# Input side of a Mamba kernel: own buffers, new slots, two accumulating DMA levels and four matmuls per sum

## The edit

The list of TensorE does the next-but-one chunk's x projection and convolution in slots 5 to 10 (before: 7 to the next chunk's 0), z in slots 0 and 1, the output projection in slot 2. The copies `xb`, `t3` and the convolution's result `cv` get buffers of their own, and `square` writes to one of its own and runs a chunk earlier. The bias of dt comes through a constant row of the matmul, so `softplus_in` has 4 instructions of 512 columns for 8 of 256. The DMAs that add eighths are gone, and `n_sum` has 4 matmuls (LEFT) for 2. ScalarE's list is in another order. Cut to this:

```diff
-LEFT = 2
+LEFT = 4
-        tmp3 = sb("tmp3", [P, ET * (TC + TAPS - 1)])
-        xb = tmp3[:, :].rearrange("p (e t) -> p e t", e=ET)
-        t3 = tmp3[:, 0:ET * TC].rearrange("p (e t) -> p e t", e=ET)
+        xb = sb("xb", [P, ET, TC + TAPS - 1])
+        t3_ = sb("t3", [P, ET, TC])
+        t3 = t3_[:]
+        cv = sb("cv", [P, ET, TC])
 # ACT: softplus_in
-                    for e in range(2):
-                        et = 2 * i + e
-                        bias = prm[c // NC][:, P_DTB + et:P_DTB + et + 1]
-                        act.activation(t1[:, et, :], pp[j % 2][:, e, :], ACT.Abs, bias=bias)
-                        last = act.activation(dl[q][:, et, :], pp[j % 2][:, e, :], ACT.Relu, bias=bias)
-                    last.then_inc(s["proj_read"], 1)
+                    act.activation(t1[:, 2 * i:2 * i + 2, :], pp[j % 2][:], ACT.Abs)
+                    act.activation(dl[q][:, 2 * i:2 * i + 2, :], pp[j % 2][:], ACT.Relu).then_inc(s["proj_read"], 1)
 # ACT: items, in order
-            items = [("front", conv_out(1)),
-                     ("own", exps(1, 0, N)),
-                     ("own", z_silu(0)),
+                square(2, 2)
+                x_norm(2, 2)
+
+            items = [("own", z_silu(0)),
                      ("own", z_silu(1)),
+                     ("front", xc_silu),
+                     ("own", exp_ln),
+                     ("own", exps(1, 0, 10)),
+                     ("front", dbc_copy),
+                     ("own", exps(1, 10, N)),
                      ("back", seed(2)),
-                     ("back", keep_xc),
-                     ("front", xc_silu),
-                     ("pre", square),
-                     ("own", exp_ln),
-                     ("front", dbc_copy),
-                     ("pre", x_norm),
+                     ("own", set_next_diag),
+                     ("front", softplus_in),
+                     ("pre", xnT_scale),
                      ("own", exps(2, 0, 8)),
-                     ("front", softplus_in),
+                     ("front", softplus_ln),
                      ("back", seed(3)),
-                     ("own", exps(2, 8, 12)),
-                     ("front", softplus_ln),
-                     ("own", exps(2, 12, N)),
-                     ("pre", xnT_scale),
-                     ("own", exps(3, 0, 8)),
-                     ("own", seed(0)),
-                     ("own", set_next_diag),
+                     ("own", exps(2, 8, N)),
                      ("pre", halo_front),
                      ("pre", xb_copy(0)),
-                     ("own", exps(3, 8, N)),
+                     ("pre", xb_copy(1)),
+                     ("pre", halo_keep),
+                     ("own", keep_xc),
+                     ("own", exps(3, 0, 4)),
+                     ("pre", conv_out(0)),
+                     ("own", seed(0)),
+                     ("own", exps(3, 4, N)),
+                     ("pre", conv_out(1)),
                      ("front", ut_copy(0)),
                      ("front", ut_copy(1)),
                      ("front", exps(0, 0, 4)),
-                     ("pre", xb_copy(1)),
-                     ("pre", halo_keep),
                      ("front", ut_copy(2)),
-                     ("front", exps(0, 4, 10)),
+                     ("own", seed(1)),
+                     ("front", exps(0, 4, 8)),
                      ("front", ut_copy(3)),
-                     ("own", seed(1)),
-                     ("front", exps(0, 10, 13)),
+                     ("front", exps(0, 8, 12)),
                      ("front", mid_copy),
-                     ("front", exps(0, 13, N)),
-                     ("pre", conv_out(0))]
+                     ("front", exps(0, 12, N)),
+                     ("far", square),
+                     ("far", x_norm)]
 # PE: n_sum
-                    pe.wait_ge(s["eighths_added"], 16 * (ET * g + et + 1))
+                    pe.wait_ge(s["quarters_added"], 16 * (ET * g + et + 1))
 # PE: items by slot
-            items = [(0, "front", conv(3)),
-                     (0, "back", n_sum(1)),
-                     (2, "own", z_part(0)),
-                     (3, "own", z_part(1)),
+            items = [(0, "back", n_sum(1)),
+                     (0, "own", z_part(0)),
+                     (1, "own", z_part(1)),
+                     (2, "late", out_proj(0)),
+                     (2, "late", out_proj(1)),
+                     (3, "front", x_proj),
                      (4, "back", n_sum(2)),
-                     (4, "front", x_proj),
-                     (5, "late", out_proj(0)),
-                     (5, "front", dt_proj),
-                     (6, "late", out_proj(1)),
-                     (7, "pre", x_transpose),
+                     (4, "front", dt_proj),
+                     (5, "pre", x_transpose),
+                     (6, "pre", x_part(0)),
+                     (7, "pre", x_part(1)),
+                     (7, "pre", conv(0)),
                      (8, "back", n_sum(3)),
+                     (8, "pre", conv(1)),
                      (9, "front", b_transpose),
-                     (10, "pre", x_part(0)),
+                     (9, "pre", conv(2)),
+                     (10, "pre", conv(3)),
                      (11, "front", u_block(0)),
                      (12, "front", u_block(1)),
                      (12, "own", n_sum(0)),
-                     (13, "pre", x_part(1)),
                      (13, "front", u_block(2)),
                      (14, "front", u_block(3)),
-                     (14, "pre", conv(0)),
-                     (15, "front", mid_state),
-                     (15, "pre", conv(1)),
-                     (15, "pre", conv(2))]
+                     (15, "front", mid_state)]
 # DVE: items by slot
                      (3, "own", zero_carry),
+                     (4, "late", residual),
                      (5, "back", gate(2)),
-                     (7, "late", residual),
-                     (7, "front", softplus_sum),
-                     (8, "front", correction),
-                     (9, "front", step_size),
+                     (6, "front", softplus_sum),
+                     (7, "front", correction),
+                     (8, "front", step_size),
                      (9, "back", gate(3)),
 # POOL: items by slot
-            items = [(1, "back", add_eighths(2)),
-                     (3, "back", add_quarters(3)),
-                     (5, "back", add_eighths(3)),
+            items = [(3, "back", add_quarters(3)),
                      (7, "own", add_quarters(0)),
-                     (9, "own", add_eighths(0)),
                      (11, "own", add_quarters(1)),
-                     (13, "own", add_eighths(1)),
                      (15, "own", add_quarters(2))]
```

More of the change, by code:

```diff
@@ L53 @@
 DBC = 96
-B_ROW, DT_ROW, C_ROW = 32, 64, 80
+B_ROW, C_ROW, DT_ROW = 32, 48, 64
 PAD = 32
@@ L65 @@
 P_CB = P_CW + ET * TAPS
-P_DTB = P_CB + ET
-P_DP = P_DTB + ET
+P_ONE = P_CB + ET
+P_DP = P_ONE + 1
 P_ALL = P_DP + ET
@@ L99, in unit, with at, job @@
     return divmod(u, NB)
[L102 to L134, removed]
+JOBS_IN = {"z": 0, "xp": 2, "dt": 3, "xt": 5, "x": 6, "conv": 8, "u": 10}
+FRONT_0 = {"xt": 0, "x": 1, "conv": 3, "xp": 5, "dt": 6, "u": 8}
+FRONT_1 = {"xt": 12, "x": 13, "conv": 15}
+FRONT = 17
+def at(kind, k, i=0):
+    if k == 0 and kind in FRONT_0:
+        return FRONT_0[kind] + i
+    if k == 1 and kind in FRONT_1:
+        return FRONT_1[kind] + i
+    m = k - {"z": 0, "xp": 1, "dt": 1, "u": 1, "xt": 2, "x": 2, "conv": 2}[kind]
+    gone = 5 if m == GC - 2 and kind == "u" or m == GC - 1 else 0
+    return FRONT + JOBS * m + JOBS_IN[kind] + i - gone
+def job(kind, g, k, i=0):
+    return JOBS * g + (at(kind, k, i) - JOBS * k)
 def build_mamba(nc, ins, seq):
@@ L160, in build_mamba @@
         zcol = sb("zcol", [P, 1])
-        xk = sb("xk", [P, TC])
+        xk = sb("xk", [P, 2, TC])
+        squares = sb("squares", [P, D])
         ssq = sb("ssq", [P, TJ])
@@ L234, in chunks @@
             return run
-        AHEAD = {"own": 0, "front": 1, "pre": 2, "back": -1, "late": -2}
+        AHEAD = {"own": 0, "front": 1, "pre": 2, "far": 3, "back": -1, "late": -2}
         def there(kind, c):
@@ L290, in store_c @@
                 q = c % 2
-                sp.wait_ge(s["proj_read"], job_xp(g) + 1)
+                sp.wait_ge(s["proj_read"], job("xp", g, c) + 1)
                 take_waits(sp, s["waited_sp"])
@@ L362, in front @@
             def front(g, c):
-                sp.wait_ge(s["proj_done"], job_xt(0, 0) + 1)
+                sp.wait_ge(s["proj_done"], job("xt", 0, 0) + 1)
                 start_x(1)
@@ L410, in set_next_diag @@
                 if c == NC - 2:
-                    act.wait_ge(s["proj_done"], job_conv(NC - 1, NC - 1, 1) + 1)
+                    act.wait_ge(s["proj_done"], job("conv", NC - 1, NC - 1, 1) + 1)
                     set_diag(1)
@@ L421, in f @@
                         act.wait_ge(s["sum_open"], 1)
-                    if et == ET - 1:
```

(132 more changed lines are left out.)

42 lines of the change are left out of this document (16 added, 26 removed).

## What the kernel has to compute

```python
xz = einsum('bld,ed->ble', rmsnorm(x, w), in_w);  xb, z = split(xz, 2)
xb = silu(causal_conv(xb, cw, 4 taps) + cb)
delta, Bm, Cm = split(xb @ xp_w.T)                 # 16, 16, 16 columns
delta = softplus(delta @ dtw.T + dtb)
dA = exp(delta[..., None] * -exp(a_log));  mi = delta[..., None] * Bm[:, :, None, :] * xb[..., None]
v = 0.6 * v + mi;  h = dA * h + v;  y = sum_n(h * C)      # step by step in time
out = ((y + dp * xb) * silu(z)) @ ow.T;  x = x + out
```

## Baseline

| what | value |
|---|---|
| median of 3 runs | 2723.3 us (2721.56 to 2725.22) |
| the profiled execution: its time, its span | 2718.49 us, 2716.7 us |
| PE (TensorE), DVE (VectorE), ACT (ScalarE), POOL busy | 84%, 71%, 66%, 70% of the span |
| from 1200 to 1800 us: PE, DVE, ACT, POOL busy | 531.98, 476.34, 456.51, 474.62 of 600 us |
| the same stretch: granted TensorE clock, DMA share | 0.95, 0.84 |
| one copy of a projection's result, 128x512 (L469 ACT) | 597 ns |
| one pass over a chunk, 128x1024 (L538, L545, L505 ACT) | 1057 ns |
| ACT_TABLE_LOAD | 1283 ns, two a chunk |
| DMAs that add halves, quarters, eighths | 1024, 512, 256 KB; 128 of each |

### Its profile

The page is one execution under the profiler, slowest core; times in us unless marked ns, Lnnn a source line. Parts: engine busy times, 40 slices in busy tenths (PEclk is TensorE's granted clock), DMA queues, the critical chain, the costliest instruction groups (busy, mean ns, idle before and its releaser), DMA issues. The chain is left out here.

```text
span 2716.7 us, 35616 instructions
## 1 busy us (share of the span) xinstructions
PE 2268.7 (84%) x10344; PEld 1306.0 (48%) x10344; DVE 1915.5 (71%) x3026; ACT 1796.5 (66%) x4082; POOL 1913.9 (70%) x1039
## 2 busy tenths in 40 slices
PE   6888888888888888888888888888888874439994
PEld 3444444444444444544444444444444433426662
DVE  1777777787777778777777777777777783562222
ACT  5777777777777778777777777777777752202223
POOL 0677777777777777777777777777777781017773
PEclk7889999999999999999999999999999886559997
DMA  4588888888888888888888888888888898304556
GB/s 136 85 145 150 148 152 147 150 148 151 150 150 150 150 149 163 154 148 159 152 152 151 150 150 150 150 150 150 150 150 150 148 164 221 124 16 94 103 102 153
DMA packets 294127, 388.05 MB, mean 143 GB/s; under 512 B 16800, under 2 KB 206496, under 8 KB 293984
## 3 DMA queue, kind: packets, MB, share of 16 engines
q0 software_dynamic: 215120, 255.89, 61.7%
q1 hardware_dynamic: 77344, 130.65, 14.4%
q10 hardware_dynamic: 1584, 0.54, 0.1%
HBM read 122.26 MB, written 34.08 MB: 58 GB/s over the span
## 5 line engine op out<-in xcount | busy, mean ns | idle before, releaser
L1099 POOL TENSOR_TENSOR da<-da,cb 128x1024 f32<-128x1024 f32 x512 | 1387.8, 2710 | 430.1 <-DVE hlast L1011 228.6
L998 DVE TENSOR_TENSOR_SCAN da<-da,pv 128x512 f32<-128x512 f32 x1024 | 1193.9, 1208 | 17.7
L823 PE MATMUL pv<-mv,ut 64*128 64x256 f32 x4096 | 754.0, 450 | 206.2 <-DVE da L998 171.8
L584 ACT ACTIVATE da<-dl,rate 128x256 f32<-128x256 f32 x2048 | 850.0, 496 | 18.1 <-PE pY L838 10.5
L823 PEld LDWEIGHTS pv<-mv,ut 64*128 64x128 f32 x4096 | 329.0, 195 | 613.7 <-DVE da L998 265.2
L992 DVE TENSOR_TENSOR pv<-pv,first 128x16 f32<-128x16 f32 x512 | 91.5, 179 | 360.9 <-PE pv L823 353.1
L694 PE MATMUL pp<-xnT,w_in 128*128 128x256 f32 x1024 | 287.2, 429 | 1.9 <-ACT xnT L461 1.9
L694 PEld LDWEIGHTS pp<-xnT,w_in 128*128 128x128 f32 x1024 | 208.1, 214 | 81.8 <-issue 50.6
L724 PE MATMUL pp<-tmp,wdiag 128*128 128x256 f32 x1024 | 245.9, 388 | 0.0
L724 PEld LDWEIGHTS pp<-tmp,wdiag 128*128 128x128 f32 x1024 | 186.7, 189 | 82.9 <-issue 60.6
L1107 POOL DMA_DIRECT2D da<-da x128 | 166.2, 1299 | 83.4 <-POOL da L1099 82.3
(11 more groups left out here) (163 smaller groups left out, 2835.0 us busy)
## 6 DMA issues: line engine op xcount, KB each, us to landing
da<-da POOLq DMA_DIRECT2D x128, 1024.0 KB, 8.3
cb<-c_rows SPq DMA_DIRECT2D x128, 512.0 KB, 5.8
da<-da POOLq DMA_DIRECT2D x128, 512.0 KB, 5.9
da<-da POOLq DMA_DIRECT2D x128, 256.0 KB, 6.9
xo<-seq SPq DMA_DIRECT2D x32, 256.0 KB, 4.4
seq<-xo SPq DMA_DIRECT2D x32, 256.0 KB, 2.2
w<-in_w SPq DMA_DIRECT2D x16, 512.0 KB, 5.4
x_in<-seq SPq DMA_DIRECT2D x31, 256.0 KB, 2.8
```

Source lines behind the costliest of these rows:

```text
L584: ins_ = act.activation(da[et][:, :, n, :], dl[q][:, et, :].rearrange("p (b t) -> p b t", b=NB), ACT.Exp, scale=rate[c // NC][:, et, n:n + 1])
L823: return pe.matmul(pv[u % 2][:, to, k * HT:(k + 1) * HT], ut[q][b][rows, et * P:(et + 1) * P], mv[q][b][rows, to, 0:HT], start=True, stop= ...
L998: dve.tensor_tensor_scan(a[:, to], a[:, to], v[:, to], 0.0, ALU.mult, ALU.add).then_inc(s["scan_done"], 1)
L1099: pool.tensor_tensor(h, h, cb[:, b, :], ALU.mult).then_inc(s["p_done"], 1)
```

## Timing with the edit

Change in run time: +5.5%.

The changed kernel takes 2873.8 us (median, 2868.88 to 2874.76) against 2722.4 us for the kernel before in the same comparison: ratio 1.0553, 95% interval 1.0535 to 1.0571, so 151 us slower.

A forecast was written before the change was run, and what follows sets the result against it. It took the chunk loop, 68.2 us a chunk, as bound by TensorE-VectorE coupling. 65 + 2.4 + 6.0 = 73.4 us, shortened to 73 by overlaps; +149 us over some 31 chunks, taken as 140: 2860 us, range 2690 to 2910.

The forecast's parts named there:

- doubled sums: Four sums a chunk get twice the matmuls: each from about 1.1 to 2.0 us, +3.7 us of TensorE time a chunk.
- The levelling: TensorE's work spread evenly over the chunk's slots; if nothing else waited, 65 us a chunk, 2620 us; chance of faster 0.18.
- Pool's and the DMA's savings: Less work for Pool and the DMA in the chunk loop, claimed to be off the path; no size given.
- The stall for the seed in slot 4: TensorE wants seed(2) 18.9 us into the chunk, ScalarE does it at about 21.3: stall of 2.4 us.
- This walk: ScalarE's list timed against TensorE's work in the chunk, claiming stalls of 2.4 us and 6.0 us.
- The stall before xnT and conv(0): From dt_proj's end ScalarE needs 14.7 us before conv(0), TensorE has 8.7 us of work between: stall of 6.0 us.
- The step from 73 us a chunk to 2860 us: +4.8 us a chunk over some 31 chunks makes +149 us, taken as 140: forecast 2860 us.

## Looking back

### Why the prediction was right

It forecast 2860 us, slower with a chance of 0.79; measured were 2873.8 us.

**The main cause.** The change gives TensorE's work new slots, but ScalarE's list delivers three results too late for them: the seed of the sum in slot 4, the scaled xnT and the copy xb. TensorE waits for them 2.6, 0.7 and 2.0 us a chunk (116 us in the 1600 us from 400 to 2000 us), and its clock falls to half behind every wait for the seed and some of the others. With the list of ScalarE alone reordered so that the three results come earlier, all work and all of TensorE's slots as changed, the kernel took 2586.1 us, 288 us less than the change and 133 us less than the kernel before. So the measured +151 us is made of a gain of 133 us, doubled sums included, and a loss of 288 us by waits and half clock (the 4 us between the sums are mostly the kernel before, which took 2722.4 us in one comparison and 2719.4 in the other). Which part of the gain is due to the new slots and which to the buffers of its own, the shorter softplus_in or the fewer DMAs was not tested.

Against the kernel before, the waits for ScalarE do not add idle time, they take the place of others: TensorE's idle time went from 7.8 to 6.7 us a chunk, and its busy time from 60.5 to 66.6 us, 3.4 us of it by the doubled sums and the rest with the lower clock.

**The levelling: right.** The prediction took TensorE and VectorE to be bound to each other, with their idle times in different slots, and said that 65 us a chunk would be left if nothing else waited, 2620 us. With the waits for ScalarE gone a chunk took 63.9 us, 61.5 of work and 2.4 of idle time, where it had 65 of work and none. TensorE's wait for the scan, 122.1 us from 400 to 2000 us before, was 29.7 us then: it shrank and did not vanish.

**The doubled sums: right.** It had +3.7 us of TensorE's time a chunk; a sum goes from 1.13 to 1.99 us, four of them make 3.4 us. On the time they cost less: put into the kernel before alone, with the last DMA level taken out, +70 us (2.3 us a chunk), since they partly fill idle time; taking them out of the changed kernel gave back 71 us. They are not enough to make the change lose: with two matmuls a sum it still took 2802.7 us, and with four and the waits gone it won.

**Pool's and the DMA's savings are off the path: right for the old slots, not for the new.** The DMA share fell from 0.85 to 0.66 and Pool's busy share from 70% to 63%, and the kernel before with that saving and the four matmuls became slower, not faster. In the changed kernel with the last DMA level put back, however, TensorE waited for it 35.3 us from 400 to 2000 us, 1.6 us a chunk. The forecast put this at nothing.

**The stall for the seed in slot 4: right in size, partly by luck.** Forecast 2.4 us, measured 2.54 us in one chunk of the trace and 2.6 us on the mean. The prediction laid ScalarE's list in time against TensorE's new slots. This walk gave ScalarE 12.5 us of work from the end of z to the seed; in the trace it took 12.3 us, but 1.39 of them were a wait for the result of x_proj, which the walk did not have. With that one item moved ahead of six exponentials the kernel took 2743.7 us, 130 us less.

**The stall before xnT and conv(0): right in place, more than twice too long.** Forecast 6.0 us. In the same chunk it is 1.93 us for xnT and 2.01 us for xb, on the mean 0.7 + 2.0 = 2.7 us. ScalarE's side of the walk held: 14.3 us from the end of dt_proj to conv(0), forecast 14.7. TensorE's did not: its work in between took 10.3 us and not 8.7, partly at half clock; the part of the x projection took 3.47 us and not 1.9.

**What the sum left out: the half clock.** The walk laid the waits next to each other as idle time. In the trace TensorE's clock falls to 1.2 GHz behind most of them. Busy time a chunk is 66.6 us after the change, at a mean granted clock of 0.92, and 61.5 us at 1.00 with the waits gone: 5.1 us. That term was missing, and two others were too high by as much: TensorE's work without idle time, taken as 65 us, is 61.5 us at full clock (the 61 us read from the rows of before, 60.5 by the window, held stretches at half clock already), and the idle time, 8.4 us forecast, is 6.7 us, 5.3 of them waits for ScalarE. So 65 + 8.4 = 73.4 us met the measured 61.5 + 5.1 + 6.7 = 73.3 us with errors that offset each other: the direction and the two places of the stalls were earned, the closeness of the sum was luck.

**The step from 73 us a chunk to 2860 us** rounded 149 down to 140 us; the measured 151 us is the unrounded one.

### What to carry to other kernels

When the slots of one engine's list move, walk the in-order lists of the engines that feed it against the new slots: an engine that is idle 38% of the time can still hold up the busiest one if a 0.5 us result stands behind 2.5 us of work that nobody waits for yet. Put such small results ahead of long work, or split the long work around them; here that was worth 288 us, while the matmuls that one would suspect first cost 70. Count a wait of TensorE as its idle time and the slow stretch that may follow it, take TensorE's own work from a stretch whose granted clock is 1.00, and take the mean of many rounds of the loop before you call one of them typical: here the rows of one chunk had 6.9 us of waits where the mean was 5.3.

### What the runs showed of the hardware

In the changed kernel waits of TensorE of 1.93, 2.42 and 2.54 us were followed by a granted clock of about 0.5 and groups of 3.5 us where 1.99 is usual, but one of 2.01 us was not: the next group took 1.97 us. Nor were those of 0.84 us (with the seed moved ahead of six exponentials) and 1.59 us (with xnT and xb earlier too), before groups of 1.97 and 1.47 us. Length alone does not decide: in the kernel before, two waits for the scan stand close together, and only the second is followed by slow matmuls:

```profile
1201.11 1.47 PE L823 MATMUL pv<-mv,ut 64*128 64x256 f32 x8 [2.55 <-DVE da L998]
1202.52 0.55 PE L769 MATMUL pD<-ident,dbc 96*128 96x96 f32 x4
1205.83 2.52 PE L823 MATMUL pv<-mv,ut 64*128 64x256 f32 x8 [2.76 <-DVE da L998]
```

The slow stretch is not of one length either. In the changed kernel it is some 3.6 us behind a wait of 2.54 us, 9.5 us behind one of 2.55 us a chunk later (from 1336.5 us on, granted clock 0.51), and 16 us behind one of 2.71 us in the chunk after that, of which TensorE worked 15.96 us. What sets the length was not settled. The Trainium skill, "TensorE: Matmul & The Clock Gate", Part 1, says that the throttled clock is the default and that activity releases it; the traces agree, the clock going to about 0.5 behind a wait and back to 1.00 as TensorE works on. The same section puts the cost of the ramp to full speed at under 1% of a typical kernel's span. Here the half clock costs 5.1 of 73.3 us a chunk, 7%, because it comes back in every chunk.
